# A four-layer graph network: attributes in two pieces summed by TensorE, a logarithm in the softmax, and convolution stripes loaded one stage ahead

## The diff under test

Sort stage: the load of the attributes is split into a first piece of 48 columns and a second of 368, each with its own semaphore. The sum over the columns is made by TensorE in the loop, as one float32 product of 128x128 with a matrix of ones in each group, added up in a PSUM bank; behind the loop VectorE reduces the 128x128 total to 32 values and scales it. Softmax stage: the exponentials are written to another buffer and the scores kept; in place of the reciprocal and the product, ScalarE takes the logarithm of the sums, VectorE subtracts it from the scores, and ScalarE takes the exponential again, in seven pieces. Convolutions: the two stripe buffers live over the node stages and the convolutions, and the first two stripes of each convolution are loaded by SyncE in the node stage ahead.

```diff
--- before.py
+++ after.py
@@ -515,12 +515,13 @@
         asum = s.sb("asum", [P, DE])
         place = s.sb("place", [P, 2, G], I32)
         rec = s.sb("rec", [P, 2, G, RW])
-        loaded, summed, meaned = s.sem("loaded"), s.sem("summed"), s.sem("meaned")
+        loaded, summed, added = s.sem("loaded"), s.sem("summed"), s.sem("added")
+        begun, SOON = s.sem("begun"), 6
         recs = s.sem("recs")
         sent = [s.sem(f"sent{p}") for p in range(2)]
         order = Order(s, k, dict(lo=k["lo"][:, 0, :], hi=k["hi"][:, 0, :], mid=k["mid"], midh=k["midh"]), k["base"][:, 0, :])
         hist = Histogram(s, k, {x: k[x][:, 1, :] for x in ("lo", "hi")}, G, k["wpart"])
-        mean = hist.out[:, 2 * NT:2 * NT + DE]
+        total = s.ps("total", [P, G * DE])
         block = s.block()
         n = T // (2 * G)
 
@@ -530,7 +531,9 @@
 
         @block.sync
         def _(sp):
-            sp.dma_start(attr[:, :, :], d["attr"].rearrange("(p t) w -> p t w", p=P)).then_inc(loaded, 16)
+            given = d["attr"].rearrange("(p t) w -> p t w", p=P)
+            sp.dma_start(attr[:, 0:SOON * 2 * G, :], given[:, 0:SOON * 2 * G, :]).then_inc(begun, 16)
+            sp.dma_start(attr[:, SOON * 2 * G:T, :], given[:, SOON * 2 * G:T, :]).then_inc(loaded, 16)
 
         @block.vector
         def _(v):
@@ -550,10 +553,10 @@
             order.onehot(v, 0, 0)
             each_ahead(v, n, body)
             hist.bases(v, k["base"][:, 1, :], k["deg_src"][:, :], k["weight_src"][:, :])
-            v.wait_ge(loaded, 16)
-            v.tensor_reduce(asum[:, :], attr[:, :, :].rearrange("p t w -> p w t"), AX.X, ALU.add).then_inc(summed, 1)
-            v.wait_ge(meaned, 1)
-            v.tensor_scalar(k["mean"][:, :], mean, 1.0 / E, None, ALU.mult).then_inc(summed, 1)
+            v.wait_ge(summed, 1)
+            v.tensor_reduce(asum[:, :], total[:, :].rearrange("p (t w) -> p w t", w=DE), AX.X, ALU.add).then_inc(added, 1)
+            v.wait_ge(added, 1)
+            v.tensor_scalar(k["mean"][:, :], asum[:, :], 1.0 / E, None, ALU.mult)
 
         @block.tensor
         def _(pe):
@@ -564,14 +567,23 @@
                         order.prepare(pe, *nxt)
                     if not isinstance(g, int) or g > 0:
                         hist.add(pe, g - 1, 1 - p)
+                    pe.matmul(total[:, :], k["ones"][:, :], attr[:, bass.ds(g * G, G), :].rearrange("p t w -> p (t w)"),
+                              start=False, stop=False, skip_group_check=True)
 
             hist.open(pe)
+            pe.matmul(total[:, :], k["zerob"][:, :], k["zerob"][:, 0:G * DE], start=True, stop=False)
             order.prepare(pe, 0, 0)
-            each_ahead(pe, n, body)
+            pe.wait_ge(begun, 16)
+            body(0, False)
+            with pe.Fori(1, SOON) as i:
+                body(i, False)
+            pe.wait_ge(loaded, 16)
+            with pe.Fori(SOON, n - 1) as i:
+                body(i, False)
+            body(n - 1, True)
+            pe.matmul(total[:, :], k["zerob"][:, :], k["zerob"][:, 0:G * DE], start=False, stop=True).then_inc(summed, 1)
             hist.add(pe, 2 * n - 1, 1)
             hist.close(pe)
-            pe.wait_ge(summed, 1)
-            pe.matmul(mean, k["ones"][:, :], asum[:, :], start=True, stop=True).then_inc(meaned, 1)
 
         @block.scalar
         def _(act):
@@ -589,8 +601,14 @@
             order.columns(act, 0, 0)
             order.columns(act, 1, 1)
             order.round_first(act)
+            act.wait_ge(begun, 16)
+            body(0, False)
+            with act.Fori(1, SOON) as i:
+                body(i, False)
             act.wait_ge(loaded, 16)
-            each_ahead(act, n, body)
+            with act.Fori(SOON, n - 1) as i:
+                body(i, False)
+            body(n - 1, True)
 
         @block.gpsimd
         def _(pool):
@@ -1215,15 +1233,35 @@
             act.wait_ge(self.stored[q], 16 * len(range(q, PR // PS, 2)))
 
 
-def dense_sum_phase(nc, d, k, name):
+AHEAD = 2
+class Stripes:
+    def __init__(self, s):
+        self.dense = s.sb("dense", [P, AHEAD, 2, NT, PS * Q], BF16)
+        self.loaded = [s.sem(f"loaded{q}") for q in range(AHEAD)]
+    def bring(self, sp, d, i):
+        first, size = STRIPES[i]
+        sp.dma_start(self.dense[:, i % AHEAD, 0:size // PS].rearrange("p s h c -> p (s h c)"),
+                     d["dense"][:, first * Q * NT:(first + size) * Q * NT]).then_inc(self.loaded[i % AHEAD], 16)
+    def landed(self, turn, i):
+        return 16 * (turn * len(STRIPES[i % AHEAD::AHEAD]) + i // AHEAD + 1)
+def dense_sum_phase(nc, d, k, name, stripes, turn_of):
 
 
     with Space(nc, name) as s:
-        A = 2
-        dense = s.sb("dense", [P, A, 2, NT, PS * Q], BF16)
+        A = AHEAD
+        dense = stripes.dense
         out, back = s.sb("out", [P, 2, PL * Q]), s.sb("back", [P, 2, PL * Q])
         acc, tp, win = ([s.ps(f"{x}{q}", [P, PL * Q]) for q in range(2)] for x in ("acc", "tp", "win"))
-        loaded = [s.sem(f"loaded{q}") for q in range(A)]
         summed, summed_out, turned, turned_out, placed, added = (
             s.sem(x) for x in ("summed", "summed_out", "turned", "turned_out", "placed", "added"))
         hot = s.sb("hot", [P, 2, PL * Q // P, P])
@@ -1235,16 +1273,15 @@
 
         @block.sync
         def _(sp):
-            for i, (first, size) in enumerate(STRIPES):
-                past(sp, summed, i - A + 1)
-                sp.dma_start(dense[:, i % A, 0:size // PS].rearrange("p s h c -> p (s h c)"),
-                             d["dense"][:, first * Q * NT:(first + size) * Q * NT]).then_inc(loaded[i % A], 16)
+            for i in range(A, n):
+                sp.wait_ge(summed, i - A + 1)
+                stripes.bring(sp, d, i)
 
         @block.tensor
         def _(pe):
             def total(i):
                 cols = STRIPES[i][1] * Q
-                pe.wait_ge(loaded[i % A], 16 * (i // A + 1))
+                pe.wait_ge(stripes.loaded[i % A], stripes.landed(turn_of, i))
                 past(pe, summed_out, i - 1)
                 for h in range(NT):
                     for c in range(3):
@@ -1334,7 +1371,7 @@
         turned, out = s.sem("turned"), s.sem("out")
         step = s.sem("step")
         lined, fulled = s.sem("lined"), s.sem("fulled")
-        expd = s.sem("expd")
+        expd, logged, lowered = s.sem("expd"), s.sem("logged"), s.sem("lowered")
         turned2, out2 = s.sem("turned2"), s.sem("out2")
         block = s.block()
         n4 = -(-CT // 4)
@@ -1384,7 +1421,15 @@
             act.wait_ge(step, 17)
             for q in range(n4):
                 a, b = 4 * q, min(CT, 4 * q + 4)
-                act.activation(val[:, a:b, :], val[:, a:b, :], ACT.Exp).then_inc(expd, 1)
+                act.activation(dst[:, a:b, :], val[:, a:b, :], ACT.Exp).then_inc(expd, 1)
+            act.wait_ge(total, 15)
+            for q in range(n4):
+                a, b = 4 * q, min(CT, 4 * q + 4)
+                act.activation(run[:, a:b, :], run[:, a:b, :], ACT.Ln).then_inc(logged, 1)
+            for q in range(n4):
+                a, b = 4 * q, min(CT, 4 * q + 4)
+                act.wait_ge(lowered, q + 1)
+                act.activation(val[:, a:b, :], val[:, a:b, :], ACT.Exp).then_inc(divided, 1)
 
         @block.vector
         def _(v):
@@ -1451,7 +1496,7 @@
             v.tensor_tensor(alike[:, :], edge[:, 2:3], edge[:, 3:4], ALU.not_equal).then_inc(total, 1)
             v.wait_ge(total, 2)
             v.wait_ge(expd, n4)
-            v.tensor_tensor_scan(rf[:, :], kept[:, 0:CL], vf[:, :], 0.0, ALU.mult, ALU.add).then_inc(total, 1)
+            v.tensor_tensor_scan(rf[:, :], kept[:, 0:CL], df[:, :], 0.0, ALU.mult, ALU.add).then_inc(total, 1)
             v.wait_ge(total, 3)
             v.scalar_tensor_tensor(bf[:, :], kept[:, 1:CL + 1], 0.0, rf[:, :], ALU.is_equal, ALU.mult).then_inc(total, 1)
             v.wait_ge(total, 4)
@@ -1485,12 +1530,10 @@
                 v.scalar_tensor_tensor(rf[:, :], away[e], full[:, e:e + 1], rf[:, :], ALU.add, ALU.max).then_inc(total, 1)
             v.wait_ge(total, 14)
             v.tensor_scalar(rf[:, :], rf[:, :], 1e-16, None, ALU.add).then_inc(total, 1)
-            v.wait_ge(total, 15)
-            v.reciprocal(rf[:, :], rf[:, :]).then_inc(total, 1)
-            v.wait_ge(total, 16)
             for q in range(n4):
                 at = slice(4 * q * P, min(CT, 4 * q + 4) * P)
-                v.tensor_tensor(vf[:, at], vf[:, at], rf[:, at], ALU.mult).then_inc(divided, 1)
+                v.wait_ge(logged, q + 1)
+                v.tensor_tensor(vf[:, at], vf[:, at], rf[:, at], ALU.subtract).then_inc(lowered, 1)
             for q in range(n4):
                 v.wait_ge(turned2, q + 1)
                 for j in range(4 * q, min(CT, 4 * q + 4)):
@@ -1855,7 +1898,7 @@
         w.then_inc(self.normed, 1)
 
 
-def node_phase(nc, d, k, layer, table=None, cuts=False):
+def node_phase(nc, d, k, layer, table=None, cuts=False, stripes=None):
 
 
 
```

(15 more changed lines are left out.)

## The program it belongs to

```python
loop = jnp.arange(n)
src, dst = concatenate([src, loop]), concatenate([dst, loop])
ea = concatenate([edge_attr, broadcast_to(edge_attr.mean(0), (n, 32))])     # mean of the attributes
m = leaky_relu(x_l[src] + x_r[dst] + ea @ W_e, 0.2)
alpha = einsum('ehc,hc->eh', m, att)
amax = segment_max(alpha, dst)
expa = exp(alpha - amax[dst])
a = expa / (segment_sum(expa, dst)[dst] + 1e-16)                            # softmax by node
out = segment_sum(x_l[src] * a[:, :, None], dst)
...
def _graph_conv(h, W, b, src, dst, out_norm, in_norm, n):
    h = (h * out_norm[:, None]) @ W
    agg = segment_sum(h[src], dst, num_segments=n)
    return relu(agg * in_norm[:, None] + b)
h = _graph_conv(features, W1, b1, src, dst, out_norm, in_norm, n)
h = _graph_conv(h, W2, b2, src, dst, out_norm, in_norm, n)
```

## Baseline

| | before |
|---|---|
| time, median of 3 runs (lowest, highest) | 3746.58 us (3745.97, 3751.62) |
| profiled execution: its time, its span | 3758.4 us, 3756.6 us |
| mean granted TensorE clock | 0.808 |
| busy: TensorE, VectorE, ScalarE, GpSimd | 63%, 67%, 30%, 42% |
| sort stage | from 87 to 678 us |
| scatters of the sort loop (L603) | 416, 965 ns each |
| convolution products (L1251) | 1500, 372 ns each |

### Profiler output for the unedited kernel

One profiled execution on the slowest core, in us unless ns is written; L12 is line 12 of the kernel. 1 busy time (PEld: TensorE's weight loads), 2 busy tenths in 40 slices (PEclk: granted clock), 3 DMA queues, 4 the chain that ended last, 5 costly groups with the idle time before them and its releaser, 6 DMA issues. The chain is left out here.

```text
span 3756.6 us, 65443 instructions
## 1 busy us (share of the span) xinstructions
PE 2371.2 (63%) x17241; PEld 1830.9 (49%) x17242; DVE 2502.0 (67%) x7712; ACT 1143.0 (30%) x3446; POOL 1594.4 (42%) x1673
## 2 busy tenths in 40 slices
PE   2333333367777750965995656655877877859698
PEld 1333333255665540753444555554666665734444
DVE  8666776756666659764777787777787786650302
ACT  0666666111111110742004565541222221010100
POOL 0677777067777600000006777754777762000000
PEclk9999999778888875986997666666666667969899
DMA  2100000166666500822772222114444545624242
GB/s 70 58 14 15 14 14 15 36 158 164 160 158 161 150 6 0 228 63 106 299 305 87 53 52 52 52 44 122 152 152 154 162 141 164 180 105 181 117 175 105
DMA packets 421307, 417.51 MB, mean 111 GB/s; under 512 B 99632, under 2 KB 387376, under 8 KB 409552
## 3 DMA queue, kind: packets, MB, share of 16 engines
q1 hardware_dynamic: 311136, 267.76, 22.6%
q0 software_dynamic: 53248, 89.99, 8.8%
q10 hardware_dynamic: 56816, 58.40, 4.6%
HBM read 249.99 MB, written 165.97 MB: 111 GB/s over the span
## 5 line engine op out<-in xcount | busy, mean ns | idle before, releaser
L1794 POOL DMA_INDIRECT rel_rows<-relation,rel_idx x416 | 396.9, 954 | 787.7 <-issue 787.7
L603 POOL DMA_INDIRECT records<-sort_rec,sort_place x416 | 401.6, 965 | 252.3 <-issue 130.3
L903 POOL DMA_INDIRECT score_rows<-left,score_ends x416 | 394.9, 949 | 261.6 <-issue 128.1
L2273 POOL DMA_INDIRECT messages<-spread_msg,spread_to x416 | 398.4, 958 | 217.9 <-issue 113.6
L1251 PE MATMUL conv_acc<-conv_dense,kept_cuts 128*128 128x512 bf16 (+1 forms) x1500 | 314.8, 372 | 39.8 <-DMA conv_dense<-dense 39.8
L1811 PE MATMUL rel_acc<-rel_hot,rel_rows 128*128 128x128 f32 x832 | 175.4, 377 | 196.3 <-issue 118.5
L1193 PE MATMUL spread_counts<-spread_both,spread_lo 128*128 128x100 bf16 x1216 | 252.5, 360 | 53.2 <-DVE spread_both L1178 53.2
L1206 ACT CAST spread_stage<-spread_counts 128x400 bf16<-128x400 f32 x304 | 149.7, 492 | 429.8 <-PE spread_counts L1193 428.8
L481 PE MATMUL sort_got<-sort_base_hi,sort_oht 128*128 128x25 bf16 x416 | 35.7, 182 | 364.2 <-ACT sort_oht L507 364.2
L1811 PEld LDWEIGHTS rel_acc<-rel_hot,rel_rows 128*128 128x128 f32 x832 | 151.2, 273 | 204.2 <-issue 141.6
L1251 PEld LDWEIGHTS conv_acc<-conv_dense,kept_cuts 128*128 128x128 bf16 x1500 | 147.7, 99 | 200.7 <-DMA conv_dense<-dense 40.3
(11 more groups left out here) (436 smaller groups left out, 6227.9 us busy)
## 6 DMA issues: line engine op xcount, KB each, us to landing
relation<-relation_out SPq DMA_DIRECT2D x50, 1280.0 KB
conv_dense<-dense SPq DMA_DIRECT2D x18, 3200.0 KB
dense<-spread_stage ACTq DMA_DIRECT2D x19, 1600.0 KB
avg_rows<-messages SPq DMA_DIRECT2D x52, 516.0 KB
score_win<-right SPq DMA_DIRECT2D x416, 64.0 KB
leftsrc<-score_rows ACTq DMA_DIRECT2D x52, 512.0 KB, 3.4
gat_rows<-leftsrc SPq DMA_DIRECT2D x52, 512.0 KB
spread_win<-table SPq DMA_DIRECT2D x416, 64.0 KB
```

The costliest lines, as they stand in the source:

```text
L603: pool.indirect_dma_start(out=d["records"][:, :], out_offset=bass.IndirectOffsetOnAxis(ap=place[:, p, u:u + 1], axis=0), in_=rec[:, p, u, ...
L903: pool.indirect_dma_start(out=rows[:, h, u, :], out_offset=None, in_=d["left"][:, :], in_offset=bass.IndirectOffsetOnAxis(ap=ends[:, h, u: ...
L1794: pool.indirect_dma_start(out=rows[:, h, u, :], out_offset=None, in_=d["relation"][:, :], in_offset=bass.IndirectOffsetOnAxis(ap=idx[:, h, ...
L2273: pool.indirect_dma_start(out=d["messages"][:, :], out_offset=bass.IndirectOffsetOnAxis(ap=to[:, h, u:u + 1], axis=0), in_=msg[:, h, u, :] ...
```

## Forecast, written ahead of the run

The prediction took four stages, run one after another, each to hold a wait on the path, so savings add: 11 + 18 + 17 + 20 = 66 us, hence 3680 us, range 3664 to 3700.

## Measured

Faster: a run takes 1.8% less time than it did.

| | before | changed |
|---|---|---|
| time, median of 4 runs (lowest, highest) | 3746.78 us (3745.97, 3751.62) | 3682.09 us (3677.04, 3682.27) |
| ratio to before, 95% interval | | 0.9821 [0.9804, 0.9838] |
| profiled execution: its time, its span | 3758.4 us, 3756.6 us | 3677.04 us, 3675.2 us |
| mean granted TensorE clock | 0.808 | 0.813 |

The changed kernel is 64.7 us faster by the medians; forecast were 66.6 us (3680, range 3664 to 3700). So a difference between the two traces counts as the change's work only where an engine's row shows what went.

The account below looks back on a forecast made before the run.

Parts of the forecast that it names:

- The start of the sort loop: Sort stage: with the first piece loaded, ScalarE starts near 92 instead of 106.0; some scatters delayed, so 11 us of 14.
- The end of the sort loop: Sort stage's end: VectorE's 22.3 us sum goes, but the last scatter must still land, so about 18 us saved.
- the wait for the last scatter: Sort loop's end: the last scatter, issued only at 654.5, must land, so about 18 of 22.3 us are saved.
- The product in the sort loop: Sort loop: the float32 product costs TensorE 0.75 us a group, follows everything urgent, and is counted as nothing.
- the strongest way to a slower kernel: Sort loop: the product sits on the chain, 104 times 0.75 us, 78 us, giving 3758 us; chance of slower 0.03.
- the forecast's 3.5 us a group: Sort loop: TensorE idles 364.2 us over 104 groups, 3.5 us each, against the product's 0.75 us.
- The softmax: Softmax stage: the 20.95 us reciprocal goes; some 8 us lies ahead of the final copies, against 25 before: 17 us saved.
- the two table loads: Softmax stage: two table loads come in with logarithms and exponentials; only some 8 us of it all lies ahead of final copies.
- The convolutions: Convolutions' start: TensorE does nothing for 10 us while the first stripe moves; loading in the node stage saves 20 us over two.
- The sum: Whole kernel: savings of 11, 18, 17 and 20 us add up to 66 us, hence 3680 us.
- The chance of 0.95 for a faster kernel: Whole kernel: chance of faster 0.95, same 0.02, slower 0.03.

## Review

### Why the prediction was right

The kernel became 64.7 us faster (3746.78 to 3682.09 us, ratio 0.9821 [0.9804, 0.9838]) because four stretches that each stood on the path were cut, and no run shows any of it coming back elsewhere. With one part at a time undone in the changed kernel, it took 16.9 us more (VectorE's sum of the attributes), 19.4 us more (the softmax with the reciprocal) and 19.4 us more (the stripes loaded in the convolution); that is 55.7 of the 64.7 us by the medians. What is left, 9 us, is close to the 10 us that the traces show for the load in two pieces, but this agreement proves little: by the intervals each of these differences is uncertain by some 9 us, and by the recorded ratios (0.9875, 0.9881 and 0.9877 against 0.9821) the three parts make 64 of 67 us. Savings in stages that follow each other behind barriers should add up, and within this noise they did.

- **The start of the sort loop, forecast 11 us of 14.** Right in size and reason. ScalarE waited 16.8 us for all attributes and now 2.6 us for the first piece; the first scatter comes 14.2 us earlier, counted from the stage's start. Then 4.2 us go again, because the large piece occupied the DMA engines until about 105 us: of the 256 packets of the first eight scatters 221 moved only after 104 us, and VectorE waited 6.84 us for those of the first group. 10.0 us stay. This part is shown by the traces, not by times: with one load the kernel was measured on another chip, and there the interval is wider than the difference.

- **The end of the sort loop, forecast 18 us.** Mis-sized: 13.7 us in the two traces, 14.6 when the sum alone was put back. The term that was wrong is the wait for the last scatter: the forecast of 18 us left some 5 us from its issue to the end of the stage, and it took 9.8 us to the next stage's first load, in the changed kernel and in those with the product twice, with the stripes loaded late and with the reciprocal alike. The recorded instruction ends after 0.96 us and the last bytes move 1 us behind it; for nearly 8 us after that no engine and no queue has a record. What holds the stage in them the runs do not show. Other rows make two simple answers unlikely. It is not the barrier alone: where VectorE's sum ended the stage, the next one started 0.9 us after the last record. And in the old loop the first four scatters had landed within 2.2 us of the issue of the last of them: VectorE's third group, which needs their buffer, did not wait then. In the Trainium skill, the page "Perfetto Trace Analysis" says in its section on the DMA instruction of GpSimd that the recorded end is that of descriptor generation and not of the data's movement, and the trace agrees (bytes move until 636.5 us, the instruction ended at 635.6). In the Trainium skill, the page "DMA: Bandwidth & Descriptors" gives about 2 us of fixed cost for a transfer in its anatomy of one DMA, which would not fill the 8; no run here separates that cost from the rest.

- **The product in the sort loop, forecast to cost nothing.** Right, and this was the strongest way to a slower kernel (104 times 0.75 us, 78 us). It took TensorE 0.77 us a group, and the stretch from the ninth to the last scatter was 527.3 us without it, 525.0 with it and 525.8 with two of it. The idle time that it had to fit into was a little smaller than forecast: the 364.2 us behind the forecast's 3.5 us a group hold 15.7 us of the wait ahead of the loop, so TensorE had 3.35 us of idle time in a group, and 2.76 us are left. GpSimd's scatters, 1.26 us from one to the next, set the loop's pace: the 407 of this stretch make 514 of its 525 us.

- **The softmax, forecast 17 us.** Right: the stage went from 119.5 to 101.7 us, and back to 119.6 with the reciprocal. The part from the sums to the first copy shrank from 24.9 to 6.7 us, for which 8 were counted. Of the two table loads (ScalarE reading in the table of another function) in the forecast only one stands in the way. The other was made by ScalarE 30 us ahead, in its idle time, right behind the first exponentials. A page of the Trainium skill, "ScalarE: Activation LUTs", says in its section on table sets that logarithm and exponential share a set and need one load between them. The trace does not bear this out for this program: it has one load of 1.28 us ahead of the logarithms and one between them and the exponentials. By the page, a common set would have saved that second one; no run here tried it.

- **The convolutions, forecast 20 us.** Right: TensorE's idle time ahead of the two fell from 39.8 to 19.7 us and rose to 40.2 when the stripes were loaded late again, and that kernel took 19.4 us more. What is left of the idle time ends with the stages' barrier. The products kept their mean of 372 ns, so the earlier start was not lost to slower stripes.

- **The sum, 66 us, against 64.7.** It came out closer than its terms, and part of that is luck: the stretches in the traces (10.0, 13.7, 17.8 and 20.1 us) make 61.6 us, because the end of the sort gave 4 us less than forecast, and the other 3 us of the measured 64.7 lie within the noise. The chance of 0.95 for a faster kernel came true in that the whole interval lies under 1; but a fall of 1.8%, as forecast and as measured, is small, and short of a threshold of 2%. The traces of the two kernels differ by 81.4 us, and whoever read them alone would have found 10 us too much in the sort loop and 7.5 us in two stages that the change does not touch. On a second chip the old loop took 547.4 us from the ninth to the last scatter, and that of the changed kernel with one load 545.2. This speaks for most of the 10 us belonging to the execution and the chip, but it is not shown: the old loop was traced only twice, and the kernel with one load on the second chip only.

### What to carry to other kernels

Where stages follow each other behind barriers, look in each at what ends the wait at its start and at its end: a whole load that the first step needs a ninth of, a sum that only the end needs, an input that was ready a stage earlier. Work may be put on an engine inside a loop for nothing as long as the engine idles longer in a round than the work takes and the work stands behind what others wait for; issuing it twice is a cheap test. Before reading two traces against each other, compare each profiled execution with its kernel's median, and take from the difference only what a row explains.

### What the runs showed of the hardware

- From the issue of the sort loop's last indirect scatter, 0.96 us as an instruction, to the start of the stage behind, 9.8 us pass, nearly 8 of them without a record of any engine or queue.
- Indirect scatters issued while a load of 6.0 MB ran were held up behind it: the first eight, issued from 95.1 to 104.1 us, moved 35 of their 256 packets before 104 us and 221 from then to 107, as the load's traffic ended (453 GB/s from 95 to 100 us, 10 from 105 on). The group issued from 95.1 us held up VectorE until 108.05.
- The same kernel took 3747.76 us on one chip and 3770.72 on another (medians of 7). Its loop of 416 scatters took 547.4 us from the ninth to the last on the slower chip and 534.8 in the first profile, with the same instructions; the scatters' busy time was the same (393 and 394 us), and what grew was GpSimd's waiting for places, from 14 to 28 us.
